# Graph block: edge groups of 256 instead of 250, base rows in a buffer of their own, earlier groups, and VectorE adding before comparing

**Profiler page.** How to read it: one execution, slowest core, us unless ns; L and a number is a source line. 1 busy time by engine, 2 the same in 40 slices (tenths; PEclk the granted TensorE clock), 3 DMA queues, 4 the chain that set the end, 5 groups by cost and what they waited for, 6 DMA issues and landing times.

```text
span 745.8 us, 15703 instructions
## 1 busy us (share of the span) xinstructions
PE 582.2 (78%) x4549; PEld 471.0 (63%) x4550; DVE 477.9 (64%) x1832; ACT 275.0 (37%) x757; POOL 524.8 (70%) x445
## 2 busy tenths in 40 slices
PE   1139879789883798888898888889888988898820
PEld 0016556479873577777777777777777777777720
DVE  3978767765633566666666666576666666665566
ACT  4854223247561143333333333333333333333102
POOL 5757887878565888877887788887888778881004
PEclk9999989979995699999999999999999999999865
DMA  9457586755453444444444444444444444441005
GB/s 221 112 152 180 147 224 175 201 130 142 116 137 80 95 116 105 108 107 106 105 107 105 106 104 106 106 105 106 106 107 105 104 106 107 105 105 48 1 0 172
DMA packets 90968, 87.11 MB, mean 117 GB/s; under 512 B 44065, under 2 KB 78351, under 8 KB 90928
## 3 DMA queue, kind: packets, MB, share of 16 engines
q0 software_dynamic: 51200, 51.67, 28.8%
q1 hardware_dynamic: 38748, 33.38, 15.9%
q10 hardware_dynamic: 980, 1.59, 0.8%
HBM read 70.15 MB, written 16.00 MB: 116 GB/s over the span
## 4 chain that ended last, share of the span: by engine, by line
PE 33%; POOL 28%; DMA 16%; issue 11%; DVE 9%; ACT 2%; SPq 0%; DVEq 0%; ACTq 0%; POOLq 0%
POOL rows L479 28%; DMA rows<-table,src_t 12%; PE bank L1402 8%; PE bank L1214 5%; PE bank L1253 3%; PE bank L1413 3%; PE bank L1339 2%; PE bank L1439 2%; PE bank L1329 2%; DMA acc<-in_x 2%; DMA base_d<-acc 2%; PE bank L1384 1%; DVE acc L1180 1%; DVE acc L727 1%; PE bank L1193 1%
## 5 line engine op out<-in xcount | busy, mean ns | idle before, releaser
L479 POOL DMA_INDIRECT rows<-table,src_t x400 | 490.0, 1225 | 144.8 <-issue 112.5
L1214 PEld LDWEIGHTS bank<-onehot,rows 125*128 125x128 f16 x1600 | 88.8, 100 | 116.5 <-issue 106.4
L1214 PE MATMUL bank<-onehot,rows 125*128 125x96 f16 x1600 | 105.2, 211 | 59.7 <-DMA rows<-table,src_t 31.6
L821 DVE TENSOR_TENSOR acc<-bank,acc 128x192 f32 x200 | 71.5, 358 | 85.0 <-PE bank L1218 82.5
L807 DVE TENSOR_SCALAR onehot<-keyrow,key_t 125x96 f16<-125x96 f16 x400 | 94.6, 318 | 43.7 <-issue 30.5
L1402 PE MATMUL bank<-work,fw 128*128 128x125 f32 x800 | 104.9, 286 | 15.1 <-ACT work L643 15.1
L1402 PEld LDWEIGHTS bank<-work,fw 128*128 128x128 f32 x800 | 96.5, 197 | 21.2 <-issue 17.7
L1384 PE MATMUL bank<-relw,work 128*125 128x257 f32 x400 | 100.5, 394 | 0.3 <-DVE work L1012 0.3
L1413 PE MATMUL bank<-fw,work 128*125 128x256 f32 x400 | 90.5, 379 | 0.0
L658 ACT ACTIVATE work<-bank,fb 128x125 f32<-128x125 f32 x200 | 56.7, 367 | 76.0 <-PE bank L1402 76.0
L1413 PEld LDWEIGHTS bank<-fw,work 128*125 128x125 f32 x400 | 73.2, 188 | 10.0
(11 more groups left out here) (228 smaller groups left out, 798.5 us busy)
## 6 DMA issues: line engine op xcount, KB each, us to landing
rows<-table,src_t POOLq DMA_INDIRECT x400, 4.3
xt_d<-acc SPq DMA_DIRECT2D x25, 125.0 KB
work<-xt_d SPq DMA_DIRECT2D x25, 125.0 KB, 3.6
work<-xn_d SPq DMA_DIRECT2D x24, 128.0 KB
work<-base_d SPq DMA_DIRECT2D x24, 128.0 KB
xn_d<-acc SPq DMA_DIRECT2D x25, 112.0 KB
base_d<-acc SPq DMA_DIRECT2D x25, 112.0 KB
out<-acc SPq DMA_DIRECT2D x5, 560.0 KB
```

Source lines behind the costliest of these rows:

```text
L479: return pool.indirect_dma_start(into, None, table, bass.IndirectOffsetOnAxis(ap=idx, axis=0))
L821: dve.tensor_tensor(acc3[:, :, ds(col, WIN)], bank[b][:, 0:2 * WIN].rearrange("p (h k) -> p h k", h=2), acc3[:, :, ds(col, WIN)], ALU.add)
L1214: pe.matmul(bank[b][:, h * WIN:(h + 1) * WIN], rows_k[k][:, part * C + h * P:part * C + (h + 1) * P], hot_k[k], start=k == 0 and part == 0 ...
```

**Starting point.**

| what | before |
|---|---|
| median of 3 runs | 746.49 us |
| the profiled execution | 747.5 us, span 745.8 us |
| TensorE matmul busy | 582.2 us (78%) |
| GpSimd busy | 524.8 us (70%), of it 490.0 in 400 gathers |
| VectorE busy | 477.9 us (64%) |
| ScalarE busy | 275.0 us (37%) |
| chain that ended last | TensorE 33%, GpSimd 28%, DMA 16%, issue 11%, VectorE 9% |

**Reference program.**

```python
xn = _layernorm(x, axis=-1)
x = x + gnn(xn, [src, dst], edge_type) + mix(xn)
x = x + ffn(_layernorm(x, axis=-1))

# gnn: for each relation r
trans = xn @ rel_weight[r]
msg = where(edge_type == r, trans[src], 0)
out += segment_sum(msg, dst) / max(count, 1)
...
# mix
qkv = xn @ w_qkv + b_qkv;  k, v = _ln(k), _ln(v)
kv = k^T v per head / N;   ret = q @ kv + xn
return gelu(ret @ w1 + b1) @ w2 + b2 + xn
...
# ffn: the better half of the nodes by xn @ wr + br
y = gelu(sel @ w1 + b1) @ w2 + b2;  y *= weight;  return scatter(y) + xn
```

**Change tried.**

- A group is 256 edges, a gather 128 rows: 196 groups and 392 gathers. The edge lists are loaded in nine pieces behind the weights, the last group is padded (its spare keys are 0.5, which match nothing).
- Groups that run ahead of the node stage: 52 (26 in the kv stage, 5, and 21 in the mix stage). Tile 0 of the node stage takes no groups, tile t takes 6 from number 52 + 6(t-1) on.
- Base rows are made in `m_out`, two buffers, with a wait for the store of two tiles back; the tile's columns of `acc` are cleared in the same step.
- VectorE centres the kv weights behind the first chunk of x, ahead of the table (before: behind the table).
- The sum of the keys k over nodes, an addition on VectorE for each tile, becomes two matmuls with a column of ones for each tile.
- VectorE adds group g ahead of comparing the keys of group g+2 (before: the other way round).

```diff
-GROUP = 2 * TOK
-GROUPS = EDGES // GROUP
-BLOCK = GROUPS // 2
+GROUP = 2 * P
+GROUPS = -(-EDGES // GROUP)
+TAIL = EDGES - (GROUPS - 1) * GROUP
+BLOCKS = (99, 97)
 GATHERS = 2 * GROUPS
 SLOTS = 8
 NODE_GROUPS = 6
-EARLY = GROUPS - TILES * NODE_GROUPS
-KV_GROUPS, WEFF_GROUPS = 30, 5
+EARLY = GROUPS - (TILES - 1) * NODE_GROUPS
+KV_GROUPS, WEFF_GROUPS = 26, 5
...
             for i in range(TILES):
                 sp.wait_ge(mixed, i + 1)
-                wait_past(sp, base_stored[i % 2], 32 * (i // 2))
-                store_rows(base_d, i, base_stored[i % 2])
+                store_rows(base_d, i, m_out[:, i % 2, :], base_stored[i % 2])
...
+            lo = BLOCKS[1] - 1
+            pool.memset(src_g[lo:, 1, :], 0)
+            pool.memset(typ_g[lo:, 1, :], 0)
+            link(pool.memset(dst_g[lo:, 1, :], N - 1))
+            pool.sem_inc(edges_padded, 1)
...
-            for ap, d in ((dst_g, dst), (typ_g, etype), (src_g, src)):
-                act.dma_start(ap, d.rearrange("(b p n) -> p b n", b=2, n=GROUP)).then_inc(edges_in, 16)
             act.dma_start(wqkv, w_qkv.rearrange("(a p) n -> p a n", p=P)).then_inc(weights_in, 16)
             act.dma_start(bqkv[0:PARTS, :], b_qkv.rearrange("(a n) -> a n", a=1).broadcast_to([PARTS, 3 * C]))\
               .then_inc(weights_in, 16)
+            act.wait_ge(edges_padded, 1)
+            start, full = BLOCKS[0] * GROUP, BLOCKS[1] - 1
+            for ap, d in ((dst_g, dst), (typ_g, etype), (src_g, src)):
+                act.dma_start(ap[:, 0, :], d[0:start].rearrange("(p n) -> p n", n=GROUP)).then_inc(edges_in, 16)
...
             def mix_step(i):
                 if i < TILES:
-                    act.activation(xs(i)[:TOK], xs(i)[:TOK], ACT.Identity, bias=means_x[:TOK, i, 0:1],
+                    wait_past(act, base_stored[i % 2], 32 * (i // 2))
+                    act.activation(m_out[:TOK, i % 2, :], xs(i)[:TOK], ACT.Identity, bias=means_x[:TOK, i, 0:1],
                                    scale=grown[:TOK, i:i + 1]).then_inc(base_done, 1)
                     act.wait_ge(h_done, i + 1)
                     wait_past(act, mix_done, i - 1)
@@ -625,14 +640,12 @@
                                               bias=beff[:, o:o + 1])
                     last.then_inc(gelu_done, 1)
 
-                s = i - 3
-                if s >= 0:
-                    act.wait_ge(base_stored[s % 2], 32 * (s // 2 + 1))
-                    last = clear(start_of(s), start_of(s) + 512)
-                    if s == TILES - 1:
+                    act.wait_ge(base_done, i + 1)
+                    last = clear(start_of(i), start_of(i) + 512)
+                    if i == TILES - 1:
                         last.then_inc(rest_cleared, 1)
 
-            for i in range(TILES + 3):
+            for i in range(TILES):
                 mix_step(i)
...
-                    act.wait_ge(acc_added, t.i * NODE_GROUPS + EARLY + NODE_GROUPS)
+                    act.wait_ge(acc_added, t.i * NODE_GROUPS + EARLY)
...
+            take_stats(0)
+            invert_deviation(0)
+            center_weights()
+            for c in range(len(CHUNKS)):
+                if c + 1 < len(CHUNKS):
+                    take_stats(c + 1)
+                if c == 2:
+                    group_bases()
+                if c > 0:
+                    invert_deviation(c)
+                    low_parts(c - 1)
+                if c == 4:
+                    take_keys()
+            low_parts(len(CHUNKS) - 1)
...
             def early_group(g, first_bank, end):
+                add(g, first_bank + g % 2, first_columns(g, 1)[0])
                 if g + 2 < end:
                     hot(g + 2, [slot_of(g + 2, 0), slot_of(g + 2, 1)])
-                add(g, first_bank + g % 2, first_columns(g, 1)[0])
...
-                if r.exists():
-
-                    dve.wait_ge(kvn_done, i - 1)
-                    dve.wait_ge(kv_added, i - 1)
-                    total = k_total[:TOK, :].rearrange("p (k n) -> p k n", k=2)
-                    dve.tensor_tensor(total, total, kvn[:TOK, r.b, 0:2, 0:P], ALU.add).then_inc(kv_added, 1)
...
-                    dve.tensor_tensor(xs(s)[:TOK], bank[s % 2][:TOK, 0:C], xs(s)[:TOK], ALU.add).then_inc(mixed, 1)
+                    dve.tensor_tensor(m_out[:TOK, s % 2, :], bank[s % 2][:TOK, 0:C], m_out[:TOK, s % 2, :], ALU.add)\
+                       .then_inc(mixed, 1)
...
-                if t.exists():
-                    cols = first_columns(t.i * NODE_GROUPS + EARLY, NODE_GROUPS)
+                groups = t.exists() and not (t.static and t.offset == 0)
+                if groups:
+                    cols = first_columns(t.i * NODE_GROUPS + (EARLY - NODE_GROUPS), NODE_GROUPS)
                 for q in range(NODE_GROUPS):
-                    if t.exists():
-                        g = t.i * NODE_GROUPS + (EARLY + q)
+                    if groups:
+                        g = t.i * NODE_GROUPS + (EARLY - NODE_GROUPS + q)
+                        in_cycle = EARLY - NODE_GROUPS + t.b * NODE_GROUPS + q
+                        add(g, in_cycle % 2, cols[q])
                         if not (t.static and g + 2 >= GROUPS):
-                            hot(g + 2, [(2 * (EARLY + t.b * NODE_GROUPS + q + 2) + k) % SLOTS for k in range(2)])
-                        add(g, (EARLY + t.b * NODE_GROUPS + q) % 2, cols[q])
+                            hot(g + 2, [(2 * (in_cycle + 2) + k) % SLOTS for k in range(2)])
...
-                        last = pe.matmul(bank[4][:, a * (P + 1):(a + 1) * (P + 1)], v, k, start=False, stop=False,
+                        pe.matmul(bank[4][:, a * (P + 1):(a + 1) * (P + 1)], v, k, start=False, stop=False,
+                                  skip_group_check=True)
+                        last = pe.matmul(bank[4][:, 258 + a:259 + a], k[:, 0:P], onesf[:TOK, 0:1], start=False, stop=False,
...
-                    if t.exists():
-                        start = EARLY + t.offset * NODE_GROUPS + q
-                        agg(t.i * NODE_GROUPS + (EARLY + q), start % 2, 2 * start,
+
+                    if t.exists() and not (t.static and t.offset == 0):
+                        start = EARLY - NODE_GROUPS + t.offset * NODE_GROUPS + q
+                        agg(t.i * NODE_GROUPS + (EARLY - NODE_GROUPS + q), start % 2, 2 * start,
```

More of the change, by code:

```diff
@@ L198, in gps_block @@
         xstd = temp(TILES)
-        k_total = temp(256)
         sq = temp(1024).rearrange("p (b n) -> p b n", b=2)
@@ L207, in gps_block @@
         means = work[:, 3600:3648]
-        ep = [fw[0:BLOCK, 512 * k:512 * k + 2 * GROUP] for k in range(8)]
+        ep = [fw[0:BLOCKS[0], 512 * k:512 * k + 2 * GROUP] for k in range(8)]
         src_g, dst_g, typ_g = [e.bitcast(i32).rearrange("p (b n) -> p b n", b=2) for e in ep[0:3]]
         src_f, dst_f, typ_f, key_f, left_f = [e.rearrange("p (b n) -> p b n", b=2) for e in ep[3:8]]
-        tmp_g = work[0:BLOCK, 0:2 * GROUP].rearrange("p (b n) -> p b n", b=2)
-        out_g = work[0:BLOCK, 512:512 + 2 * GROUP].rearrange("p (b n) -> p b n", b=2)
+        tmp_g = work[0:BLOCKS[0], 0:2 * GROUP].rearrange("p (b n) -> p b n", b=2)
+        out_g = work[0:BLOCKS[0], 512:512 + 2 * GROUP].rearrange("p (b n) -> p b n", b=2)
         thr = work[:, 1024:1048]
@@ L225, in gps_block @@
         cap_g = work[:, 1262:1264]
-        left_t = work[:TOK, 1300:1300 + 2 * GROUPS].rearrange("p (s g) -> p s g", s=2)
-        left_rel = work[:TOK, 1960:1962]
+        left_t = work[:, 1300:1300 + 2 * GROUPS].rearrange("p (s g) -> p s g", s=2)
+        left_rel = work[:, 1960:1962]
         any_f = work[0:1, 1970:1971]
@@ L238, in gps_block @@
         m_h = ctmp[:, 512:1012].rearrange("p (b h n) -> p b h n", b=2, h=2)
+        m_out = work[:, 512:1024].rearrange("p (b n) -> p b n", b=2)
         weff = work[:, 0:512].rearrange("p (a n) -> p a n", a=2)
@@ L276, in sems @@
             return [sem(n) for n in names.split()]
-        edges_in, weights_in, small_in, ffn_w_in = sems(
-            "edges_in weights_in small_in ffn_w_in")
+        edges_padded, edges_in, weights_in, small_in, ffn_w_in = sems(
+            "edges_padded edges_in weights_in small_in ffn_w_in")
         pool_link, dve_link, act_link, pool_consts, keys_ready, acc_cleared, cnt_cleared = sems(
@@ L291, in gps_block @@
             "xn_done hi_done lo_done turned xt_done")
-        kv_done, squared, var_done, kstd_done, kstd_link, kvn_done, kv_added, kv_summed, vrow_zero = sems(
-            "kv_done squared var_done kstd_done kstd_link kvn_done kv_added kv_summed vrow_zero")
+        kv_done, squared, var_done, kstd_done, kstd_link, kvn_done, kv_summed, vrow_zero = sems(
+            "kv_done squared var_done kstd_done kstd_link kvn_done kv_summed vrow_zero")
         wq_ready, vec_ready, vec_turned, vrow_ready, outer_done, kvt_ready, wq_turned, wqt_ready = sems(
@@ L341, in _, with store_rows @@
         def _(sp):
-            def store_rows(to, i, signal):
+            def store_rows(to, i, rows_ap, signal):
```

(114 more changed lines are left out.)

1 line of the change is left out of this document (removed).

**After the run.** The kernel now needs 5.5% less time.

The changed kernel takes 705.54 us (median of 4 runs, 700.82 to 708.19) against 746.36 us before: ratio 0.945, 95% interval 0.939 to 0.951. The forecast was 750 us.

A forecast was written before the change was run, and what follows sets the result against it. GpSimd's unbroken gathers behind the first node group were taken to set the end: that group's time T = 161 + 84 + 6.5 = 251.5, plus 279 x 1.53 us of gathers and a 72.6 us tail, T + 499, gave 750 us, range 736 to 762.

The forecast's parts named there:

- the proviso: GpSimd's gathers: one of 128 rows costs what one of 125 does, so 12 fewer at 1.53 us save 18 us.
- the sum: Whole kernel: time of the first node group T + 279 x 1.53 + 72.6 = T + 499 us, with T = 251.5.
- 279 gathers at 1.53 us: GpSimd behind the first node group: 280 gathers follow without a stop, counted as 279 x 1.53 us.
- the first node group: End of the mix stage: its sum, awaited by GpSimd, comes at T = 161 + 84 + 6.5 = 251.5 us; 228.8 before.
- the tail: From last gather to kernel end: 745.8 - 673.2 = 72.6 us, left alone by the change.
- The other way that the forecast named: Mix stage: stores land soon enough to keep the gathers' pace, T near 222, kernel 721 us; faster by over 1%: 0.18.
- The pace before: GpSimd in the kernel before: 400 gathers, one every 1.52 us or so, never stopping after the first node group.
- The mix stage: ScalarE waits for the store of tile i-2: 7 us every two tiles, 3.5 us a tile, 84 us for 24 tiles.
- The centring of the weights ahead of the table: VectorE: 8.4 us of centring ahead of the table, where only 2.8 us were idle; gathers start some 6 us later.
- Adding before comparing: VectorE's new order, adding a group ahead of comparing later keys: priced at nothing.

**Why the prediction was wrong.**

**The main cause of the gain is the price of one gather.** A gather of 128 rows keeps GpSimd busy for 0.946 us in the median, where one of 125 rows took 1.212 us, and lands in 2.8 us where it took 4.3. The kernel before with nothing changed but gathers of 128 rows (three of them not used) took 683.7 us against 745.6 us (ratio 0.917, 0.911 to 0.922); the changed kernel with its gathers cut to 125 rows, which leaves three edges of each half group out, took 752.7 us (ratio 1.011, 1.004 to 1.018). So the whole gain of 5.5% comes from the count of rows, and the rest of the change costs about 22 us (705.5 against 683.7). Nearly all of that is lost ahead of the node stage, whose first tile came at 249.6 us in the changed kernel and at 228.5 us in the old one with 128 rows.

**The step that failed** is the proviso on which the sum stood, that a gather of 128 rows costs what one of 125 does. From it came 279 gathers at 1.53 us, 427 us behind the first node group, and a node stage that goes at GpSimd's pace. The runs showed that gathers of 128 rows can follow each other every 1.25 us (0.95 and 0.30 of issue), so that 12 of them, one tile's, take 15.0 us. The node stage took 16.5 us a tile in place of 18.35: GpSimd waits for TensorE there (44.0 us of it from 262 to 630 us, where it was 8.2 us from 262 to 690 us before). From the first node group to the last gather it took 629.9 - 241.95 = 388 us. That alone is 39 us of the 44.5 us by which the forecast missed; the first node group came 9.5 us earlier than forecast, and the tail was 4 us longer. The page of before held a hint: 51,200 packets for 400 gathers are 128 a gather, more than its 125 rows.

The other way that the forecast named, stores that land soon enough for the first node group at 222 us and a time of 721 us, did not happen either: the stores were waited for, and the time still came out below it, by the price of the gathers.

In a kernel that gathers eight counts of rows in turn, 96, 112, 128, 120 and 126 rows cost 0.91 to 0.99 us, 125 rows 1.20, 124 rows 1.28 and 127 rows 2.55. The Trainium skill, page "DMA: Bandwidth & Descriptors", section "Why a DMA increments its semaphore by 16 and not by 1", has a rule that bears on this: but for some direct copies issued from GpSimd, a transfer is spread over the largest number of engines, up to 16, that divides the size of the slowest dimension on both of its sides. By that rule 128 rows go over 16 engines, 125 over 5 and 127 over one. The order of the eight prices agrees; no run here shows which engines a gather used.

**The pace before was read rightly.** With gathers of 125 rows the node stage goes at the gathers' pace: one every 1.52 us, 12 to a tile, 18.3 us, and 18.24 us measured again in the changed kernel with 125 rows. That kernel, which fulfils the proviso, took 752.7 us where 750 was forecast for the change. Part of that closeness is luck, as errors cancel: its first node group came at 246.6 us (251.5 forecast), its gathers behind that took 431 us (427 forecast), and its tail 71.0 us (72.6 forecast).

**The mix stage was lengthened, as forecast, and its size was overstated.** The forecast had ScalarE waiting for the store of two tiles back, 3.5 us a tile and the first node group at 251.5 us. It waited 36.7 us for stores, the tiles stood 3.19 us apart (2.26 before), and the group came at 241.95 us. With four buffers in place of two the tiles stood 2.30 us apart and the kernel took 686.6 us: the two buffers cost 17 us by the ratios to the kernel before (0.945 and 0.923), 19 us by the medians.

**The centring of the weights ahead of the table delayed the gathers, as forecast.** 6 us were forecast; the first gather came at 53.9 us against 46.7. With the centring put back alone, the first gather came at 44.9 us and the kernel took 700.1 us. The ratios to the kernel before (0.942 and 0.945) have intervals that overlap, so what the new place costs the whole kernel stays open.

**Adding before comparing was priced at nothing.** With the order put back alone the kernel took 701.1 us; the intervals overlap, so it is worth nothing or slightly harmful, and not a source of the gain.

**The tail was taken as unchanged.** From the last gather to the end it was 72.6 us before and is 706.4 - 629.9 = 76.5 us after. Its main part did stay: from the spreading of the last tile's counts to the end it is 59.8 us before and 60.6 after.

**What to carry to other kernels.**

Give a gather a count of rows with a large divisor up to 16: pad 125 indices to 128 and let the matmul ignore three rows. That alone took this kernel from 745.6 to 683.7 us, more than the redesign that it came with. A price per instruction that is carried over to a new shape is an assumption; the packets of its queue are a place to check it. And where a buffer's reuse waits for a store, count the whole loop through it: two buffers cost 17 to 19 us here, and two more took it back.

**What was not expected of the hardware.**

- The time of a gather is not set by its rows alone: 0.91 us for 96 rows, 0.95 for 128, but 1.20 for 125, 1.28 for 124 and 2.55 for 127.
- Landing follows: 4.3 us in the median for 125 rows and 2.8 us for 128.
- The gathers' queue counts 128 packets a gather at 125 rows and 48 at 128 rows, for nearly the same bytes.
